# The inverse transform of a long convolution: float32 products replaced by three float16 products of split operands

**Trace summary.** One profiled execution on the slowest core, in us unless ns is written; L12 is line 12 of the kernel. 1 busy time (PEld: TensorE's weight loads), 2 busy tenths in 40 slices (PEclk: granted clock), 3 DMA queues, 4 the chain that ended last, 5 costly groups with the idle time before them and its releaser, 6 DMA issues.

```text
span 434.1 us, 5730 instructions; the slowest of 8 cores (431.8 to 434.1 us)
## 1 busy us (share of the span) xinstructions
PE 408.0 (94%) x1804; PEld 228.6 (53%) x1804; DVE 310.6 (72%) x482; ACT 156.0 (36%) x197; POOL 86.1 (20%) x49
## 2 busy tenths in 40 slices
PE   1379998999999999999999999999999999999995
PEld 0334447744787758874854456444445444444441
DVE  3884699999606987719749288988887666666667
ACT  2585626324330220022351243766662222222220
POOL 0000002202203855500000742355551000000000
PEclk9999999888888888888879999999999999999999
DMA  8996000000000000400247511333100020000002
GB/s 183 327 318 195 0 0 2 0 2 0 0 2 0 0 2 0 145 2 0 99 75 194 147 54 50 97 99 99 48 2 2 0 98 2 0 2 1 2 0 97
DMA packets 15015, 25.42 MB, mean 59 GB/s; under 512 B 1797, under 2 KB 6021, under 8 KB 14986
## 3 DMA queue, kind: packets, MB, share of 16 engines
q1 hardware_dynamic: 14690, 24.94, 19.3%
q10 hardware_dynamic: 296, 0.12, 0.1%
HBM read 22.96 MB, written 2.10 MB: 58 GB/s over the span
## 4 chain that ended last, share of the span: by engine, by line
PE 88%; DVE 3%; DMA 3%; issue 2%; ACT 2%; SPq 1%; DVEq 0%; ACTq 0%
PE ps L331 18%; PE ps L333 18%; PE ps L332 18%; PE ps L419 15%; PE ps L438 8%; PE ps L540 5%; DMA inw_f<-in_in_w 3%; PE ps L382 1%; DVE xres L1249 1%; PE ps L459 1%; SPq L276 1%; PE ps L344 1%; ACT xt_hi L669 1%; PE ps L394 1%; PE ps L534 0%
## 5 line engine op out<-in xcount | busy, mean ns | idle before, releaser
L1249 DVE SCALAR_TENSOR_TENSOR xres<-ps,pick,xres 128x512 f32<-128x512 f32 x128 | 86.8, 741 | 0.0
L419 PE MATMUL ps<-z,fwd 128*128 128x256 f32 x256 | 67.3, 432 | 1.2 <-ACT inv L689 1.2
L419 PEld LDWEIGHTS ps<-z,fwd 128*128 128x128 f32 x256 | 56.1, 220 | 11.7 <-issue 2.0
L1235 DVE TENSOR_TENSOR hid_lo<-relu,hid_hi 128x512 f16<-128x512 f32 x32 | 24.7, 772 | 41.3 <-ACT hid_hi L813 41.1
L810 ACT ACTIVATE relu<-ps,b 128x512 f32<-128x512 f32 x32 | 22.0, 687 | 89.4 <-PE ps L333 89.4
L1328 POOL TENSOR_TENSOR w_lo<-wst,w_hi 128x1024 f16<-128x1024 f32 x16 | 34.0, 2130 | 89.9 <-DVE gated L1109 55.8
L333 PE MATMUL ps<-ht_hi,w_lo 128*128 128x512 f16 (+1 forms) x136 | 49.8, 366 | 0.0
L332 PE MATMUL ps<-ht_lo,w_hi 128*128 128x512 f16 (+1 forms) x136 | 49.8, 366 | 0.0
L331 PE MATMUL ps<-ht_hi,w_hi 128*128 128x512 f16 (+1 forms) x136 | 49.8, 366 | 0.0
L331 PE MATMUL ps<-w_hi,hid_hi 128*128 128x512 f16 x128 | 48.5, 379 | 0.6 <-DVE xres L1249 0.6
L333 PE MATMUL ps<-w_hi,hid_lo 128*128 128x512 f16 x128 | 48.5, 379 | 0.0
(11 more groups left out here) (177 smaller groups left out, 552.3 us busy)
## 6 DMA issues: line engine op xcount, KB each, us to landing
wst<-in_w1t SPq DMA_DIRECT2D x8, 512.0 KB, 3.7
wst<-in_w2t SPq DMA_DIRECT2D x8, 512.0 KB, 4.6
inw_f<-in_in_w SPq DMA_DIRECT2D x3, 1024.0 KB, 15.5
x_sb<-in_x SPq DMA_DIRECT2D x8, 256.0 KB, 8.8
decay<-in_decay SPq DMA_DIRECT2D x1, 2048.0 KB, 20.6
xres<-in_x SPq DMA_DIRECT2D x8, 256.0 KB, 6.4
out<-xres SPq DMA_DIRECT2D x8, 256.0 KB, 2.1
ow<-in_out_w SPq DMA_DIRECT2D x1, 1024.0 KB, 7.1
```

Source lines behind the costliest of these rows:

```text
L419: last = mm(o, fwd[:, at, :], z[tr % 2][:, pos, src, :], start=src == 0, stop=src == 1)
L1235: tt(hid_lo[n % NHB][:, :], relu[n % 2][:, :], hid_hi[n % NHB][:, :], ALU.subtract).then_inc(h_l, 1)
L1249: stt(x1, bank(B_ACC + t), pick[m][:, t * NE + e:t * NE + e + 1], x1, ALU.mult, ALU.add).then_inc(o_d, 1)
```

**Timings so far.**

| what | value |
|---|---|
| profiled execution, its own time | 435.61 us |
| its span | 434.1 us |
| TensorE matmul busy | 408.0 us (94%) |
| VectorE busy | 310.6 us (72%) |
| `inverse`, 128 float32 matmuls of 256 columns | 34.0 us busy |
| `merge` of `inv_hl`, 20 float16 matmuls | 4.0 us busy (2.5 + 0.8 + 0.4 + 0.3) |
| TensorE waits for the ScalarE copy of `inv` | 1.2 us |
| granted TensorE clock, 60 to 70 us | 1.00 |
| granted clock in every stretch from 75 to 222 us | 0.81 |
| granted clock, 222 to 240 us | 0.85 |
| granted clock, 240 to 434 us | 1.00 |

**Computes.**

```python
def attn(u):                         # u = layernorm(x), 1024 x 512 per core
    up = u @ in_w + in_b             # 512 -> 1536 = 12 blocks of 128 channels
    uc = short_conv3(up) + short_b   # three taps per channel
    x0, x1, v = split(uc)            # 512 channels each
    k = (filter_mlp(pos) * decay).T  # filter of length 1024 per channel
    vx = v * x1
    n = 2 * L
    y = irfft(rfft(vx, n=n) * rfft(k, n=n), n=n)[..., :L]
    v = y + vx * filt_bias
    return (v * x0) @ out_w + out_b
x = x + attn(layernorm(x))
x = x + masked_mlp(layernorm(x))     # 512 -> 2048 -> 512, top 4 of 16 blocks
```

**Change tried.** The inverse no longer uses the float32 matrix `inv`. The seven merges of `inv_hl` and their ScalarE copies are gone, and three small VectorE operations before the filter taps set the rows of `inv_hl` that the merge had formed. `y` is split into float16 parts: ScalarE copies `y` to `y_high` (`high_y`, 8 calls) and VectorE subtracts (`low_y`, 8 calls). `inverse` makes three float16 products where it made one float32 product, in other PSUM banks. The projection of block 10 stands before the first half of the inverse, with its evacuation and short convolution moved likewise; the split of `out_b` moves to an earlier place. Several buffers have new addresses.

```diff
-        inv = sb("inv", IM, [P, NMAT, P], F32)
-        fwd_hl, inv_hl = (sb(n, KH + 12800 * i, [P, 2, NMAT, P], F16) for i, n in enumerate(("fwd_hl", "inv_hl")))
+        fwd_hl, inv_hl = (sb(n, at, [P, 2, NMAT, P], F16) for n, at in (("fwd_hl", KH), ("inv_hl", IM)))
...
+        def inv_bank(i):
+            return (4, 2, 4, 2, 2, 4, 2, 4)[i]
...
             def project(s):
                 wait(pe, up_ev, s - 1)
-                if s in (NJ - 2, NJ - 1):
-                    pe.wait_ge(iv_ev, s - NJ + 5)
+                if s == NJ - 1:
+                    pe.wait_ge(iv_ev, 3)
...
             def inverse(i):
                 h, c, gi = i // 4, i // 2 % 2, i % 2
-                pe.wait_ge(py_d, NPAIR * h + 2 * c + 2)
-                wait(pe, iv_ev, i - 1)
+                pe.wait_ge(y_l, NPAIR * h + 2 * c + 2)
                 if i < 2:
-                    pe.wait_ge(up_ev, NJ - 3 + i)
-                if i in (4, 5):
-                    pe.wait_ge(up_ev, NJ - 5 + i)
-                b = 2 + 2 * (i % 2)
+                    pe.wait_ge(up_ev, NJ - 2 + i)
+                elif i == 5:
+                    pe.wait_ge(up_ev, NJ)
+                else:
+                    pe.wait_ge(iv_ev, (0, 0, 1, 2, 4, 0, 5, 6)[i])
+                if i == 0:
+                    pe.wait_ge(inv_set, 3)
+                b = inv_bank(i)
...
-                        last = mm(o, y[h][:, pos, src, cs], inv[:, at:at + 2, :].rearrange("p a n -> p (a n)"),
-                                  start=src == 0, stop=src == 1)
+                        hi, lo = (part[h][:, p, second, src, cs] for part in (y_high, y_low))
+                        last = mm3(o, (hi, lo), [inv_hl[:, part, at:at + 2, :].rearrange("p a n -> p (a n)") for part in range(2)],
+                                   src == 0, src == 1)
...
             project(2)
             pe.wait_ge(k_tap, NT)
-            pe.wait_ge(inv_in, 32)
-            for b in range(NMB, NMB + 4):
-                merge(b)
             project(3)
-            for b in range(NMB + 4, 2 * NMB):
-                merge(b)
-            pe.wait_ge(mg_ev, 2 * NMB)
             for n in range(NPAIR):
                 forward(n)
...
+            project(10)
             for i in range(4):
                 inverse(i)
-            project(10)
             project(11)
...
+            def high_y(i):
+                h, p = divmod(i, NPAIR)
+                act.wait_ge(py_d, i + 1)
+                if i == 0:
+                    act.wait_ge(bf_d, 3 * ND)
+                wait(act, y_l, i - NPAIR + 1)
+                fn(y_high[h][:, p, :, :, :], y[h][:, 2 * p:2 * p + 2, :, :], ACT.Copy).then_inc(y_h, 1)
...
+            dve.wait_ge(inv_in, 32)
+            top, bottom = ((inv_hl[at, :, 1:4:2, :], inv_hl[at, :, 0:3:2, :]) for at in (slice(0, 64), slice(64, P)))
+            v.tensor_copy(top[0], top[1]).then_inc(inv_set, 1)
+            v.tensor_copy(bottom[1], bottom[0]).then_inc(inv_set, 1)
+            dve.wait_ge(inv_set, 2)
+            v.tensor_scalar(bottom[0], bottom[0], -1.0, None, ALU.mult).then_inc(inv_set, 1)
             dve.wait_ge(decay_in, 16)
...
+            def low_y(i):
+                h, p = divmod(i, NPAIR)
+                dve.wait_ge(y_h, i + 1)
+                tt(y_low[h][:, p, :, :, :], y[h][:, 2 * p:2 * p + 2, :, :], y_high[h][:, p, :, :, :], ALU.subtract) \
+                    .then_inc(y_l, 1)
```

More of the change, by code:

```diff
@@ L82, in build @@
         inw_hi, inw_lo = (sb(n, INW + 12 * K * i, [P, 3, KD, D], F16) for i, n in enumerate(("inw_hi", "inw_lo")))
-        inw_f = [sb(f"inw_f{c}", at, [P, KD, D], F32) for c, at in enumerate((IM, R56, R56 + 8 * K))]
+        inw_f = [sb(f"inw_f{c}", at, [P, KD, D], F32) for c, at in enumerate((KH + 13 * K, R56, R56 + 8 * K))]
         acc_v = [sb(f"acc_v{i}", R56 + 4 * K * i, [P, L], F32) for i in range(2)]
@@ L110, in build @@
         y = [sb(f"y{h}", (R56, ZHL)[h], [P, NPOS, 2, W], F32) for h in range(NHALF)]
+        y_parts = [sb(f"y_parts{h}", (R56, ZHL)[h], [P, NPAIR, 2, 2, 2, W], F16) for h in range(NHALF)]
+        y_low = [parts[:, :, 0, :, :, :] for parts in y_parts]
+        y_high = [sb("y_high0", KS, [P, NPAIR, 2, 2, W], F16), y_parts[0][:, :, 1, :, :, :]]
         iv = [sb(f"iv{h}", (Z32, KS)[h], [P, NPOS, 2, GH, P], F32) for h in range(NHALF)]
@@ L114, in build @@
         o_t = sb("o_t", VX, [P, 16, W], F32)
-        yconv = sb("yconv", R56 + 8 * K, [P, NT, GH, P], F32)
+        yconv = sb("yconv", KH + 24 * K, [P, NT, GH, P], F32)
         g_at = (KH + 8 * K, XT)
@@ L194, in build @@
         pt_1, pt_d, py_d = (sem(n) for n in ("pt_1", "pt_d", "py_d"))
+        y_h, y_l, inv_set = sem("y_h"), sem("y_l"), sem("inv_set")
         iv_mm, iv_ev, ib_d = (sem(n) for n in ("iv_mm", "iv_ev", "ib_d"))
@@ L252, in wait_piece_room @@
                 eng.wait_ge(up_mm, NJ)
-                eng.wait_ge(iv_mm, 2 * GH)
+                eng.wait_ge(iv_mm, 3 * GH)
             if i == 1:
@@ L424, in inverse @@
                 h, c, gi = i // 4, i // 2 % 2, i % 2
-                pe.wait_ge(py_d, NPAIR * h + 2 * c + 2)
-                wait(pe, iv_ev, i - 1)
+                pe.wait_ge(y_l, NPAIR * h + 2 * c + 2)
                 if i < 2:
-                    pe.wait_ge(up_ev, NJ - 3 + i)
-                if i in (4, 5):
-                    pe.wait_ge(up_ev, NJ - 5 + i)
-                b = 2 + 2 * (i % 2)
+                    pe.wait_ge(up_ev, NJ - 2 + i)
[6 more added lines that the diff above has]
+                b = inv_bank(i)
                 cs = slice(gi * P, (gi + 1) * P)
                 for k in range(4):
+                    p, second = divmod(4 * c + k, 2)
                     pos = 4 * c + k
@@ L437, in inverse @@
                         at = 2 * src if pos == 0 else 1 + 3 * pos + 1 - src
-                        last = mm(o, y[h][:, pos, src, cs], inv[:, at:at + 2, :].rearrange("p a n -> p (a n)"),
-                                  start=src == 0, stop=src == 1)
+                        hi, lo = (part[h][:, p, second, src, cs] for part in (y_high, y_low))
+                        last = mm3(o, (hi, lo), [inv_hl[:, part, at:at + 2, :].rearrange("p a n -> p (a n)") for part in range(2)],
+                                   src == 0, src == 1)
                 last.then_inc(iv_mm, 1)
             def merge(b):
-                m, n = divmod(b, NMB)
-                hl = (fwd_hl, inv_hl)[m]
+                hl = fwd_hl
                 o = bank((0, 1, 6, 7)[b % 4])
                 wait(pe, mg_ev, b - 3)
-                if n == 0:
+                if b == 0:
                     for pair, second in enumerate((ident16, minus16)):
@@ L455, in merge @@
                 else:
-                    rows = slice(4 * n, min(4 * n + 4, NMAT))
+                    rows = slice(4 * b, min(4 * b + 4, NMAT))
                     to = o[:, 0:(rows.stop - rows.start) * P]
@@ L685, in take_merge @@
             def take_merge(b):
-                m, n = divmod(b, NMB)
-                rows = slice(4 * n, min(4 * n + 4, NMAT))
+                rows = slice(4 * b, min(4 * b + 4, NMAT))
                 act.wait_ge(mg_mm, b + 1)
-                fn((fwd, inv)[m][:, rows, :].rearrange("p a n -> p (a n)"),
+                fn(fwd[:, rows, :].rearrange("p a n -> p (a n)"),
                    bank((0, 1, 6, 7)[b % 4])[:, 0:(rows.stop - rows.start) * P], ACT.Copy).then_inc(mg_ev, 1)
@@ L723, in take_iv @@
                 act.wait_ge(iv_mm, i + 1)
-                fn(iv[h][:, 4 * c:4 * c + 4, :, gi, :], bank(2 + 2 * (i % 2), 2).rearrange("p (f k q) -> p f k q", f=4, k=2),
+                fn(iv[h][:, 4 * c:4 * c + 4, :, gi, :], bank(inv_bank(i), 2).rearrange("p (f k q) -> p f k q", f=4, k=2),
                    ACT.Copy).then_inc(iv_ev, 1)
@@ L773, in _ @@
             act.wait_ge(inw_l, 3)
-            for b in range(NMB, 2 * NMB):
-                take_merge(b)
             evacuate(2)
+            take_k(0)
             evacuate(3)
-            for n in range(NPAIR):
+            for n in range(1, NPAIR):
                 take_k(n)
@@ L783, in _ @@
                 evacuate(s)
+            act.wait_ge(ob_in, 16)
+            fn(ob_hi, out_b, ACT.Copy, scale=SW).then_inc(ob_h, 1)
             for n in range(NPAIR, 2 * NPAIR):
@@ L788, in _ @@
             evacuate(8)
+            for i in range(2):
+                high_y(i)
             evacuate(9)
-            act.wait_ge(ob_in, 16)
-            fn(ob_hi, out_b, ACT.Copy, scale=SW).then_inc(ob_h, 1)
+            for i in range(2, 6):
+                high_y(i)
+            evacuate(10)
+            for i in range(6, 8):
+                high_y(i)
             for i in range(4):
                 take_iv(i)
-            evacuate(10)
             evacuate(11)
@@ L1088, in _ @@
             nyquist(1)
+            dve.wait_ge(ob_h, 1)
+            stt(ob_lo, out_b, SW, ob_hi, ALU.mult, ALU.subtract).then_inc(ob_l, 1)
+            def low_y(i):
[3 more added lines that the diff above has]
```

(17 more changed lines are left out.)

**Outcome.** Run time went down by 1.6%.

The changed kernel took 429.38 us (median of 6 runs), the kernel before 435.8 us beside it: a ratio of 0.984, with a 95% interval of 0.981 to 0.988. It is 6.4 us (1.6%) faster, where 448 us had been forecast. A second measurement of the same two kernels gave 429.37 and 435.66 us. In some executions all or part of a die is granted a lower clock than the other cores and ends later, as in the one of the six that took 449.39 us, so medians are given and only kernels measured together are compared.

A forecast was written before the change was run, and what follows sets the result against it. The prediction took TensorE to bound the kernel where the change acts: +16.8 us for the inverse and -3.5 us for the merge gave +13.3 us, 449.7 us; about 1.5 us off for the clock gave 448 us, likely 439 to 455.

The forecast's parts named there:

- the count of the matmuls: In the inverse, 384 float16 matmuls of 131 ns replace 128 float32 ones: 50.4 us for 33.6 us, +16.8 us.
- The removed merge: Before the first forward transform, dropping the inverse matrix's merge lets it start near 63 us, not 66.49 us: -3.5 us.
- The splits of y: Eight splits on ScalarE and VectorE fall where both have room, and the new order keeps TensorE supplied: counted as nothing.
- the clock rises near 230 us: Whatever work stands there, the clock rises then, so some later work may run at full clock: about -1.5 us.
- The other side: From the last forward transforms on, float16 work lifts the clock early; inverse 41.8 us, total about 428 us; faster: chance 0.10.

**Why the prediction was wrong.**

**The main cause.** The kernel is faster because the inverse needs a quarter fewer TensorE column passes. Before, it made 64 float32 products of 256 columns, and each ran as two instructions of 263 ns, so 525 ns a product at a granted clock of 0.81. Now each product is three float16 matmuls of 131 ns, 394 ns. With a fourth float16 product added to each, which restores the columns and nothing else, the kernel took 430.5 us beside 423.8 us without it, so the fewer columns are worth 6.7 us there, where the kernel before took 433.65 us. On the profiled core, in the execution of 428.98 us, the stretch from the last forward matmul to the end of the inverse is 8.4 us shorter than before, on a clock of 0.81 throughout.

**The step that failed: the count of the matmuls.** The prediction took the 128 matmul instructions of the inverse in the profile for 128 products and multiplied by three, to get 384 float16 matmuls and +16.8 us. The program has 8 calls x 4 positions x 2 sources = 64 products; the profile after shows 192 float16 matmuls. The price that it gave to one, 131 ns, was right. With the right count the same sum is 192 x 131 ns = 25.2 us for 33.6 us, or -8.4 us. This error of 25 us is what put the forecast on the wrong side. A sign was there: a float32 instruction of 256 columns took the same 0.26 us as a float16 one of 512 columns, twice the float16 price of a column. The code beside the profile, 64 calls against 128 instructions, would have shown that each product is two such instructions. The Trainium skill, in "FP8 and Floating Point Precision", section "TensorE Precision Notes", says that true FP32 takes four passes through the array; this case agrees, 525 ns a product against 131 ns for a float16 matmul of the same 256 columns.

**The removed merge was priced too high.** The prediction gave it -3.5 us, out of 4.0 us of matmuls and a wait of 1.2 us. On the profiled core the forward transforms start 5.5 us earlier but end only 1.5 us earlier, and the changed kernel with the seven merges put back took 424.9 us beside 423.8 us, 1.1 us more and hardly clear of the scatter. The prediction had looked at whether `z` was ready for the first forward transform, and not at who comes next: the transposes of `vx` wait for VectorE's short convolutions and the GpSimd product, 2.37 us, the second half of the first forward transforms waits 1.86 us for a ScalarE copy, and behind these waits the clock is halved for some matmuls (0.43 us apart instead of 0.26 us). VectorE was 98% busy from 60 to 82 us before, so it was the next limit. The Trainium skill, "TensorE: Matmul & The Clock Gate", Part 1, describes an activity monitor that halves the clock after idleness; the trace agrees here, with 0.71 granted from 80 to 90 us behind the waits, against 0.81 before the change. In the output product it doesn't: 0.50 was granted there for stretches of 2 us in which the rows show TensorE busy throughout.

**The splits of y were rightly counted as nothing.** VectorE is busy 10.6 us more, and TensorE has no wait in the inverse. This rests on the order of the lists. With block 10 projected behind the first four inverse calls again, and ScalarE's copies placed to suit, the kernel took 422.6 us beside 414.6 us for the kernel with the merges put back: TensorE waited 5.2 us in the inverse, once, and the next 24 matmuls ran at half clock. How much of that lies in TensorE's order and how much in the place of ScalarE's copies is open.

**The clock was priced with the wrong sign for a kernel that got shorter.** The prediction took it that the clock rises near 230 us whatever work stands there, and took off 1.5 us, for a slower kernel would have had more work behind that point. No run shows such a fixed time. What the trace shows is that the output product, 10 us earlier, ran 29.0 us in place of 25.5 us, at a mean granted clock of 0.79 in place of 0.90, and that the clock was 1.00 from 236 us on rather than from 232 us. So 3.5 us of the 9.9 us that had been gained by the end of the inverse were lost there. Why the clock rises when it does was not tested. The same page of the Trainium skill tells of a limiter that holds a die at 13/16 of the clock while three or more cores run dense matmuls. The 0.81 from 75 to 222 us before fits that level. Two things measured here don't fit the rule: from 240 to 400 us all eight cores were granted 1.00 with TensorE busy for over 159 of 160 us, and after the change cores 2 and 3 were at 1.00 from 130 to 160 us while core 0 of the same die was at 0.81.

**The other side was seen, for the wrong reason.** The forecast's case for a faster kernel was a clock that float16 work would lift, at 428 us. The clock did not rise: it was 0.81 in the whole inverse of the profiled core, as before. Cores 2 and 3 were granted 0.94 to 1.00 there, but had been at 1.00 already in the float32 forward transforms ahead of it. That the measured 429.4 us lies near 428 us is luck; it came from fewer columns.

What stays open: where the kernel before took 433.65 us and the changed one 423.81 us beside it, 9.8 us apart, the fewer columns account for 6.7 us and the removed merges for 1.1 us; the other 2.0 us were not isolated. New banks, new buffer addresses and the moved split of `out_b` were not tested by themselves.

**What to carry to other kernels.**

Before multiplying a count of the profile, tie it to the calls in the code: a float32 matmul appeared here as two instructions, and cost as much as four float16 matmuls of its columns. Three float16 products in place of a float32 one then save a quarter of TensorE's time, as long as another engine has room to make the parts and the order gives them time. Work taken away in front of a busy neighbour engine is worth only the distance to that engine's next delivery; and where the granted clock is not constant, work that moves to another time can run at another clock: here 3.5 us of the gain were lost that way.

**What the runs showed of the hardware that was not expected.**

- The granted clock fell well below 0.81 while TensorE's rows show it busy all the time: 0.55 from 224 to 228 us before and from 228 to 232 us after, both within the output product of float32 matmuls of 512 columns.
- Cores of one execution differ with the same program: after the change cores 2 and 3 had spans of 406.9 and 406.8 us at a clock of 0.98, beside 424.5 to 427.3 us on the other cores, two of them on the same die. The slowest core sets the time, so nothing of this is seen in the result.
- The chip matters: the kernel before took 426.5 us on one and 435.7 and 433.65 us on another, a difference of 7 to 9 us, larger than the 6.4 us that the change gained. A variant and its reference have to be measured together.
